# Spiking two-layer block on one core: residual and bias moved off VectorE and into ScalarE and accumulating DMAs

## What was changed

For tiles 0 to 14 ScalarE now writes scale * PSUM + bias into the residual buffer in one operation per k, placed after the batch-norm operations of the next tile's units. GpSimd waits for a tile's three results and issues four DMAs, one per time step, that read x from HBM and add it to the buffer in SBUF. SyncE waits for each of these before it stores that time step; it issues two more of the next tile's hidden loads ahead of the stores than it did. VectorE no longer takes part in these tiles' results. The last tile is done as before, its residual being loaded at n = 14 of SyncE's loop.

```diff
--- before.py
+++ after.py
@@ -150,6 +150,7 @@
         final_done = sem("final_done")
         final_read = sem("final_read")
         resid_loaded = [sem(f"resid_loaded{r}") for r in range(RESIDS)]
+        resid_added = [[sem(f"resid_added{r}_{t}") for t in range(T)] for r in range(RESIDS)]
         resid_biased = sem("resid_biased")
         stored = [sem(f"stored{r}") for r in range(RESIDS)]
 
@@ -195,10 +196,7 @@
                              ).then_inc(h_loaded[u % UNITS], 16)
 
             def load_resid(n):
-                if n >= G:
-                    return
-                if n >= RESIDS:
-                    sp.wait_ge(stored[n % RESIDS], 16 * T * (n // RESIDS))
+                sp.wait_ge(stored[n % RESIDS], 16 * T * (n // RESIDS))
                 for t in range(T):
                     sp.dma_start(resid[:, n % RESIDS, t * PAIR:(t + 1) * PAIR, :, :].rearrange("p b k n -> p b (k n)"),
                                  dram(x, t, pair_of(n))).then_inc(resid_loaded[n % RESIDS], 16)
@@ -227,20 +225,20 @@
             sp.wait_ge(affine2_ready, HP)
             for r in range(STAGES):
                 sp.wait_ge(h_stored[r], 16 * len(JOBS) // STAGES)
-            load_resid(0)
             load_hidden(UNITS + 4)
             load_hidden(UNITS + 5)
-            load_resid(1)
-            load_resid(2)
             for n in range(1, G):
                 load_hidden((n + 1) * HP)
                 load_hidden((n + 1) * HP + 1)
-                sp.wait_ge(g2_read, n * KC)
+                load_hidden((n + 1) * HP + 2)
+                load_hidden((n + 1) * HP + 3)
                 for t in range(T):
+                    sp.wait_ge(resid_added[(n - 1) % RESIDS][t], 16 * ((n - 1) // RESIDS + 1))
                     store_result(n - 1, t)
-                for q in range(2, HP):
-                    load_hidden((n + 1) * HP + q)
-                load_resid(n + 2)
+                load_hidden((n + 1) * HP + 4)
+                load_hidden((n + 1) * HP + 5)
+                if n == G - 2:
+                    load_resid(G - 1)
             for t in range(T):
                 sp.wait_ge(final_read, t + 1)
                 store_result(G - 1, t)
@@ -338,15 +336,29 @@
             for i in range(2):
                 scale_hidden(HP - 1, i)
 
-            for n in range(G):
+            def result(n, k):
+                e = n * KC + k
+                act.wait_ge(g2_done, e + 1)
+                if k == 0 and n >= RESIDS:
+                    act.wait_ge(stored[n % RESIDS], 16 * T * (n // RESIDS))
+                act.activation(resid[:, n % RESIDS, :, k, :], by_sample[:, e % 2, :, :], ACT.Identity,
+                               scale=scale2[:, 1, k:k + 1], bias=par2[:, 0, k:k + 1]).then_inc(g2_read, 1)
+
+            for r in range(STAGES):
+                act.wait_ge(h_stored[r], 16 * len(JOBS) // STAGES)
+            act.wait_ge(affine2_ready, HP)
+            for n in range(G - 1):
                 for k in range(KC):
-                    if n < G - 1:
-                        for u in ((n + 1) * HP + 2 * k, (n + 1) * HP + 2 * k + 1):
-                            for i in range(2):
-                                scale_hidden(u, i)
-                    act.wait_ge(resid_loaded[n % RESIDS], 16 * T * (n // RESIDS + 1))
-                    v = resid[:, n % RESIDS, :, k, :]
-                    act.activation(v, v, ACT.Identity, scale=1.0, bias=par2[:, 0, k:k + 1]).then_inc(resid_biased, 1)
+                    for u in ((n + 1) * HP + 2 * k, (n + 1) * HP + 2 * k + 1):
+                        for i in range(2):
+                            scale_hidden(u, i)
+                    if k > 0:
+                        result(n, k - 1)
+                result(n, KC - 1)
+            act.wait_ge(resid_loaded[(G - 1) % RESIDS], 16 * T)
+            for k in range(KC):
+                v = resid[:, (G - 1) % RESIDS, :, k, :]
+                act.activation(v, v, ACT.Identity, scale=1.0, bias=par2[:, 0, k:k + 1]).then_inc(resid_biased, 1)
 
         @block.vector
         def _(dve):
@@ -604,7 +616,7 @@
             def result(n, k):
                 e = n * KC + k
                 dve.wait_ge(g2_done, e + 1)
-                dve.wait_ge(resid_biased, e + 1)
+                dve.wait_ge(resid_biased, k + 1)
                 dve.scalar_tensor_tensor(out=resid[:, n % RESIDS, :, k, :], in0=by_sample[:, e % 2, :, :],
                                          scalar=scale2[:, 1, k:k + 1], in1=resid[:, n % RESIDS, :, k, :],
                                          op0=ALU.mult, op1=ALU.add).then_inc(g2_read, 1)
@@ -615,19 +627,13 @@
                     for i in range(6):
                         lif2(u, 0, i)
                         lif2(u + 1, 1, i)
-                        if g == 0 and i == 2:
-                            result(n - 1, 0)
-                        if g == 1 and i == 3:
-                            result(n - 1, 2)
                     fire2(u, 0)
                     fire2(u + 1, 1)
-                    if g == 0:
-                        result(n - 1, 1)
             result(G - 1, 0)
             result(G - 1, 1)
             k, n = KC - 1, G - 1
             half = (n * KC + k) % 2
-            dve.wait_ge(resid_biased, G * KC)
+            dve.wait_ge(resid_biased, KC)
             for t in range(T):
                 at_t = slice(t * PAIR, (t + 1) * PAIR)
                 dve.wait_ge(final_done, t + 1)
@@ -651,6 +657,12 @@
                 else:
                     cols, high, low = C, w2_hi[:, q - 9, :], w2_lo[:, q - 9, :]
                 pool.tensor_tensor(low, w_turned[:, q % 4, 0:cols], high, ALU.subtract).then_inc(w_lo_set, 1)
+
+            for n in range(G - 1):
+                pool.wait_ge(g2_read, (n + 1) * KC)
+                for t in range(T):
+                    pool.dma_start(resid[:, n % RESIDS, t * PAIR:(t + 1) * PAIR, :, :].rearrange("p b k n -> p b (k n)"),
+                                   dram(x, t, pair_of(n)), accum_op=ALU.add).then_inc(resid_added[n % RESIDS][t], 16)
 
         @block.tensor
         def _(pe):
```

## The program it belongs to

```python
def lif(x_seq):                       # over the T=4 time steps
    def step(v, x):
        v = v + (x - v) / TAU         # TAU = 1.5
        s = (v >= 1.0)
        v = v * (1.0 - s)
        return v, s
...
h = batchnorm(gn(x), fc2_gamma, fc2_beta)                # gn: 16 groups, per time step and sample
h = lif(h)
h = einsum('tbcn,hc->tbhn', h, fc1_w) + fc1_b            # 384 -> 1536
h = batchnorm(h, fc1_gamma, fc1_beta)                    # statistics over t, b and n
h = lif(h)
out = x + einsum('tbhn,ch->tbcn', h, fc2_w) + fc2_b      # 1536 -> 384
```

## Baseline

| | before |
|---|---|
| time, median of 3 | 1769.72 us (1769.47 to 1770.41) |
| time of the profiled execution | 1769.78 us |
| span of the profile | 1768.0 us |
| TensorE busy | 1571.1 us (89%) |
| VectorE busy | 1469.4 us (83%) |
| ScalarE busy | 817.3 us (46%) |
| GpSimd busy | 21.4 us (1%) |
| DMA | 459.02 MB, mean 260 GB/s |

### Its profile

The page is one execution under the profiler, slowest core; times in us unless marked ns, Lnnn a source line. Parts: engine busy times, 40 slices in busy tenths (PEclk is TensorE's granted clock), DMA queues, the critical chain, the costliest instruction groups (busy, mean ns, idle before and its releaser), DMA issues.

```text
span 1768.0 us, 22831 instructions
## 1 busy us (share of the span) xinstructions
PE 1571.1 (89%) x9300; PEld 908.1 (51%) x9300; DVE 1469.4 (83%) x2051; ACT 817.3 (46%) x691; POOL 21.4 (1%) x28
## 2 busy tenths in 40 slices
PE   0304999999999999999789799999999999999998
PEld 0202555555555555555445455555555555555555
DVE  5996777777776777779599999999999999999994
ACT  1504555555555555554343645444455445444440
POOL 0400000000000000000000000000000000000000
PEclk9656999999999999999998899999999999999999
DMA  9972666666666666445856877777877877777841
GB/s 325 367 287 107 256 257 250 236 240 241 255 255 255 255 255 255 201 203 203 350 210 237 310 296 286 285 278 293 308 279 283 314 292 291 284 275 297 302 154 55
DMA packets 125929, 459.02 MB, mean 260 GB/s; under 512 B 13568, under 2 KB 15104, under 8 KB 125696
## 3 DMA queue, kind: packets, MB, share of 16 engines
q1 hardware_dynamic: 119040, 452.82, 66.8%
q10 hardware_dynamic: 6784, 4.74, 0.8%
HBM read 264.85 MB, written 192.68 MB: 259 GB/s over the span
## 4 chain that ended last, share of the span: by engine, by line
PE 64%; DVE 30%; issue 3%; DMA 2%; ACT 1%; DVEq 0%; ACTq 0%
PE psum L692 39%; PE psum L709 24%; DVE x_mem L538 7%; DVE lif_state L535 7%; DVE spikes_mem L380 5%; DVE spikes_mem L550 2%; DVE mem L494 2%; DVE mem L550 2%; DVE mem L608 2%; DMA h_spill<-mem 1%; DMA mem<-in_L_conv_fc_w 1%; DVE h_moments L559 1%; DVE tiny L365 1%; DVE tiny L364 1%; ACT x_mem L290 0%
## 5 line engine op out<-in xcount | busy, mean ns | idle before, releaser
L692 PE MATMUL psum<-mem 128*128 128x392 fp8e4 x4608 | 777.2, 330 | 43.1 <-DVE mem L486 22.7
L692 PEld LDWEIGHTS psum<-mem 128*128 128x128 f16 x4608 | 448.2, 97 | 371.8 <-issue 53.6
L494 DVE BATCH_NORM_STATS2 mem<-mem 128x6 f32<-128x392 f32 x768 | 378.3, 555 | 208.8 <-ACT mem L299 208.5
L306 ACT ACTIVATE x_mem<-x_mem,affine 128x1568 f32<-128x1568 f32 x192 | 314.8, 1686 | 371.0 <-DMA x_mem<-h_spill 361.8
L299 ACT ACTIVATE mem<-psum 128x1568 f32<-128x1568 f32 x192 | 283.2, 1476 | 367.5 <-PE psum L692 353.5
L535 DVE SCALAR_TENSOR_TENSOR lif_state<-x_mem 128x784 f32<-128x784 f32 x288 | 267.4, 966 | 1.1 <-DVE affine L575 0.7
L538 DVE SCALAR_TENSOR_TENSOR x_mem<-lif_state,x_mem 128x784 f32<-128x784 f32 x288 | 267.5, 967 | 0.6
L709 PE MATMUL psum<-spikes_mem,w_hi 128*128 128x392 fp8e4 x1152 | 239.6, 330 | 22.4 <-DVE spikes_mem L550 22.4
L709 PE MATMUL psum<-mem,w_hi 128*128 128x392 fp8e4 x1152 | 244.4, 328 | 12.6 <-DVE mem L550 12.6
L709 PE MATMUL psum<-mem,w_lo 128*128 128x392 fp8e4 x1152 | 244.2, 328 | 0.0
L709 PE MATMUL psum<-spikes_mem,w_lo 128*128 128x392 fp8e4 x1152 | 239.1, 329 | 0.0
(11 more groups left out here) (83 smaller groups left out, 280.1 us busy)
## 6 DMA issues: line engine op xcount, KB each, us to landing
h_spill<-mem SPq DMA_DIRECT2D x192, 784.0 KB, 3.4
x_mem<-h_spill SPq DMA_DIRECT2D x96, 1568.0 KB, 8.4
x_mem<-in_x SPq DMA_DIRECT2D x112, 588.0 KB, 8.2
mem<-in_x SPq DMA_DIRECT2D x64, 588.0 KB, 11.3
out<-mem SPq DMA_DIRECT2D x64, 588.0 KB, 5.2
mem<-in_L_conv_fc_w ACTq DMA_DIRECT2D x2, 2304.0 KB, 19.9
par<-in_L_conv_fc_b ACTq DMA_DIRECT2D x1, 1.5 KB, 20.4
par<-in_L_conv_fc_gamma ACTq DMA_DIRECT2D x1, 1.5 KB, 20.3
```

Source lines behind the costliest of these rows:

```text
L306: act.activation(hid[:, u % UNITS, i, :], hid[:, u % UNITS, i, :], ACT.Identity, scale=affine2[:, 0, m:m + 1], bias=affine2[:, 1, m:m + 1] ...
L494: ins = dve.bn_stats(h_stats[:, m, s * T + t, :], stage[:, j % STAGES, t * PN:(t + 1) * PN])
L692: ins = pe.matmul(halves[:, j % 2, t, :], w[:, k, m * P:(m + 1) * P], spikes1[:, s % SPIKE_RING, k, t * PN:(t + 1) * PN], start=(n == 0), ...
```

## A guess before measuring

The prediction took an alternating chain of waits between VectorE and TensorE in the second stage as the bound; 1.6 to 1.8 us less for each of 15 tiles, about 25 us, led to 1746 us, range 1740 to 1768.

## Measured

Run time went down by 1.5%.

| | before | after |
|---|---|---|
| time, median (lowest to highest) | 1769.6 us (1768.66 to 1770.41) | 1742.69 us (1742.45 to 1743.33) |
| ratio, 95% interval | | 0.9849 [0.9833, 0.9864] |
| span of the profile | 1768.0 us | 1741.1 us |

The kernel became 26.9 us faster (1769.6 - 1742.69), 1.5%. The forecast was 1746 us with a range of 1740 to 1768.

A forecast was written before the change was run, and what follows sets the result against it.

The forecast's parts named there:

- The bound: Second stage: VectorE and TensorE alternate in a chain of waits, 49.77 us a turn against TensorE's own 48.0 to 48.4.
- its own sum: Second stage: TensorE without gaps saves 1.6 to 1.8 us for each of 15 tiles, about 25 us, all on the path.
- VectorE's load: Second stage: without three 1.85 us results and their wait on TensorE, it falls from about 48 to about 42.5 us a tile.
- The clock: Second stage: no loss of clock expected, since the first stage holds the full clock with TensorE busy throughout.
- ScalarE's order and the hidden loads: Next tile's units: last scalings end some 35 us after a tile's end, spikes near 50, wanted near 69; accumulation to 20 harmless.
- ScalarE's reads of PSUM: Second stage, ScalarE: three reads a tile near 1.5 us each, within 25 us of work a tile, as now.
- DMA: Second stage: same useful bytes at a share of 0.78; reading the buffer too may lift it to about 0.9.
- The way to a slower kernel: Accumulating DMAs over 30 us a tile or choked queues starve TensorE 2 to 4 us a tile, about 1795 us; slower 0.14.

The follow-up runs named there:

- run 160: Not a follow-up run: part of "TensorE can run 160 matmuls", the matmuls that take 26.87 us a turn in the kernel before.

## Afterwards

### Why the prediction was right

**The main cause.** The time fell by 26.9 us, from 1769.6 to 1742.69, because VectorE no longer waits for the end of TensorE's tile, and forms that tile's result, ahead of the spikes that TensorE needs next. Before, the two engines alternated in a loop: TensorE ends a tile, VectorE forms the tile's last result, k = 2 (1.85 us), then does 21 us more of the next tile's recurrence, then TensorE can run 160 matmuls (26.87 us). That is 49.77 us a tile, while TensorE's own work is 48.00 us; 15 turns, each 1.77 us over that, make 26.6 us. Afterwards 4480 matmuls run in one piece of 748.63 us, at 0.167 us each. The kernel before with nothing changed but that k = 2 result, formed two recurrence steps later, took 1743.76 us: four recurrence operations of 0.885 us left the loop, which comes to about 46.2 us (an estimate, 49.77 less these four) and so under TensorE's 48.00, and practically the whole gain came without anything else of the change.

**The bound was read rightly.** The prediction said that neither engine was the bound by itself, took the loop of 49.77 us from the chain of waits, set it against TensorE's 48.0 us and came to about 25 us. Measured were 26.9 us. The forecast of 1746 us leaves 1.3 us more than its own sum gives (1769.72 - 25 = 1744.7), for losses that did not come.

**VectorE's load was named beside the wait, and only the wait counts.** The prediction said that the change takes three results "and with them the wait on TensorE" from VectorE, whose load falls from about 48 to about 42.5 us a tile, and it did not say which of the two opens the gaps. The load did fall (42.52 us in 48). But with three filler operations a tile that filled VectorE to 48.00 of 48 us and waited for nothing, the changed kernel took 1743.95 us. With the same fillers made to wait for TensorE's products, the k = 2 one cut to 1.56 us, it took 1766.05 us. Same work within 0.4 us a tile, 22 us apart: it is the wait with work behind it that matters. The waits alone, with no work behind them, took 1750.21 us, since the loop is then 48.45 us.

**The clock.** It stayed at 1.00 with TensorE busy throughout, as predicted. The prediction took the first stage for its evidence, where TensorE has no gaps; it did not ask what gaps would cost. In the kernel before they were 1.57 or 1.58 us and the clock held. With gaps of 1.95 or 1.96 us, in the changed kernel with the waits and longer fillers put back, half of the turns lost 1.67 us to it (see below).

**ScalarE's order and the hidden loads.** The prediction put the end of the last scalings 35 us after a tile's end, the spikes made from them at 50 us, and TensorE's need of them at 69 us, some 20 us of slack, if the accumulation stayed under 20 us. This is right in its parts: after the tile that ends at 1304.9 us, they came at 35.7, 49.3 and 69.2 us. From the changed kernel's timelines, in this order: ScalarE's k = 2 result, its last scalings, VectorE's comparisons that write the spikes, and TensorE's matmuls where it reaches them:

```profile
1304.90 1.66 ACT L344 ACTIVATE mem<-psum,par,scale 128x1568 f32<-128x1568 f32 x1 [10.13 <-PE psum L721]
...
1337.34 3.28 ACT L304 ACTIVATE x_mem<-x_mem,affine 128x1568 f32<-128x1568 f32 x2 [0.56 <-DMA x_mem<-h_spill]
...
1350.73 3.48 DVE L562 TENSOR_SCALAR spikes_mem<-x_mem 128x3136 fp8e4<-128x3136 f32 x2
...
1374.06 0.83 PE L721 MATMUL psum<-spikes_mem,w_hi 128*128 128x392 fp8e4 x4
```

ScalarE's reads of PSUM, put at 1.5 us each, took 1.65. The accumulating DMAs landed in 11.5 us (median, longest 19.9), the hidden loads in 12.0 instead of 8.4, and no TensorE wait came of it. VectorE waits for ScalarE's scalings 68.3 us in all, which costs nothing, because its spikes are ready 20 us ahead of their use. Issuing two hidden loads earlier, alone, in the kernel before changed nothing: 1770.54 us, ratio 1.0 [0.9991, 1.001].

**DMA.** The share was put at about 0.9 from 0.78 and came to 0.93 to 0.96. The way to a slower kernel, accumulating DMAs that take over 30 us or choke the queues, did not happen, so no run tests its price. (Its own sum, 15 tiles of 2 to 4 us on 1744.7, gives 1775 to 1805 us, with 1790 in the middle and not 1795.) The accumulation raised the share of the DMA engines and bought nothing that the move of one result did not: with that move alone the share was 0.79 to 0.84.

### What to carry to other kernels

Where two engines have almost the same work a tile and both show small gaps, look in the chain of waits for a loop through both, and count only what stands on it: moving one operation and its wait a few steps later, so that less work stands between the end of its wait and what the other engine needs, can be worth as much as taking all such work away. It is enough to bring the loop under the other engine's own work. Try the reordering of one line before moving work to other engines and queues. An engine in its program's order puts every wait in front of all that follows, so a wait for another engine's end belongs as late as the freeing of its buffer allows.

### What the runs showed of the hardware

**A gap of 1.96 us can cost the clock; gaps of 1.31 and 1.58 us did not.** In the changed kernel with filler operations on VectorE, each made to wait for TensorE's product (1790.31 us), TensorE had a gap of 1.95 or 1.96 us in 13 of 14 turns. After seven of them it resumed at a granted clock of 0.77 over 7.3 us (the level of 1.2 GHz for part of it), and the turn was 1.67 us longer: 51.82 against 50.15 us. With gaps of 1.57 or 1.58 us (the kernel before) and 1.31 us (the k = 2 filler shorter) it never happened in 14 turns each. So 0.65 us less on VectorE's side of the loop were worth 24.3 us of the kernel, 1790.31 against 1766.05. Between 1.58 and 1.95 us the runs have a single gap, of 1.67, and it cost nothing.

**GpSimd's DMA issue and VectorE's comparisons disturb each other.** In the changed kernel with VectorE's waits for TensorE put back and no work behind them (1750.21 us) GpSimd issued its four DMAs just when VectorE wrote spikes. The comparisons of that run that write one of the two spike buffers (ns min/median/max, first and last start us):

```profile
L562 DVE TENSOR_SCALAR mem<-x_mem x48: 1777/1784/2471, 1001.0 to 1715.3; 128x3136 fp8e4<-128x3136 f32 x48
```

GpSimd's issue in the timeline of the same run:

```profile
1309.46 7.07 POOL L675 DMA_DIRECT2D mem<-in_x  x4 [41.38 <-ACT mem L344]
```

In the changed kernel itself the issue mostly falls between the comparisons. Once it does not, and both are longer, the issue (the second line) and the pair of comparisons (the third):

```profile
1306.86 4.91 POOL L664 DMA_DIRECT2D mem<-in_x  x4 [43.11 <-ACT mem L344]
...
1066.75 6.30 POOL L664 DMA_DIRECT2D mem<-in_x  x4 [42.94 <-ACT mem L344]
...
1068.97 3.77 DVE L562 TENSOR_SCALAR spikes_mem<-x_mem 128x3136 fp8e4<-128x3136 f32 x2
```

The four issues took 7.07 us instead of 4.91, and single comparisons up to 2.47 us instead of 1.78; an undisturbed pair takes 3.48 us. In the kernel before, which has no such DMA, none took over 1.79. The Trainium skill, "SBUF — State Buffer", section "Who interferes with whom", says that GpSimd and VectorE's faster two-port operations share a port pair, and that the one that comes second waits; the traces agree, in both directions: a comparison lost 0.2 to 0.7 us and the four issues 1.4 to 2.2 us. That the port is the reason was not tried. The losses matter only where such a comparison stands on the loop.
